# LSTM with a residual add: other sizes and places for GpSimd's copies of weights, states and inputs

### What does this kernel compute?

```python
def _lstm(x, h0, Wx, Wh, b):           # x: (8, 256, 256), h0: (8, 256), Wx and Wh: (256, 1024)
    xW = jnp.einsum('ntd,dk->ntk', x, Wx) + b
    def step(carry, xw_t):
        prev_h, prev_c = carry
        a = xw_t + prev_h @ Wh
        i = sigmoid(a[:, :H]); f = sigmoid(a[:, H:2*H]); o = sigmoid(a[:, 2*H:3*H])
        g = tanh(a[:, 3*H:])
        next_c = f * prev_c + i * g
        next_h = o * jnp.tanh(next_c)
        return (next_h, next_c), next_h
    ...                                # scanned over the 256 time steps
y = x + lstm(x, cond, Wx, Wh, b)       # float32 throughout
```

### Which lines change?

In place of two one-piece buffers, filled one in each step, there is one buffer `wx_pair` with both halves c of a piece; GpSimd fills it in even steps with one instruction of 256 columns, after a wait until the last product that used it is done. The h of each step is copied to the history in the step after it, both halves in one instruction. The turned input is moved in two halves, in the last step of a block (c = 0) and in the second step of the next (c = 1), where it was moved whole in the block's first step. `piece_go` now comes from the memset in every step. The counts of the semaphores follow.

```diff
--- before.py
+++ after.py
@@ -61,7 +61,8 @@
 
         wx = sb("wx", [P, NC, 4 * HID])
         wh = sb("wh", [P, NC, 4 * HID])
-        wx_piece = [sb(f"wx_piece{s}", [P, P]) for s in range(BODY)]
+
+        wx_pair = sb("wx_pair", [P, NC, P])
         b_in = sb("b_in", [NM, P])
         bias = sb("bias", [P, NM])
         ident = sb("ident", [P, P])
@@ -234,42 +235,46 @@
             for tile in (xproj_first, *xproj):
                 nc.gpsimd.memset(tile[:, :, :], 0.0).then_inc(pads_set, 1)
 
-            def keep_h(group):
-                for c in range(NC):
-                    pool.wait_ge(h_ready[c], BODY * (group + 1) + 1)
-                blk, at = divmod(BODY * group - LEAD, BLOCK)
+            def keep_h(t):
+                blk, at = divmod(t - LEAD, BLOCK)
                 if at == 0 and blk < NBLK - 1:
                     pool.wait_ge(h_turned, blk + 1)
-                for c in range(NC):
-                    new = h[:, c, 0:KEPT:KEPT // BODY, :]
-                    if blk < NBLK - 1:
-                        last = nc.gpsimd.tensor_copy(hist[:, :, c, :, at:at + BODY], new.rearrange("p t (q e) -> p q e t", q=NQ))
-                    else:
-                        last = nc.gpsimd.tensor_copy(hist_last[:, c, :, at:at + BODY], new.rearrange("p t n -> p n t"))
-                last.then_inc(hist_ready, 1)
+                new = h[:, :, place(t), :]
+                if blk < NBLK - 1:
+                    done = nc.gpsimd.tensor_copy(hist[:, :, :, :, at].rearrange("p q c e -> p c q e"),
+                                                 new.rearrange("p c (q e) -> p c q e", q=NQ))
+                else:
+                    done = nc.gpsimd.tensor_copy(hist_last[:, :, :, at], new)
+                done.then_inc(hist_ready, 1)
+
+            def move_xT(c, count):
+                pool.wait_ge(xT_set, count)
+                nc.gpsimd.tensor_copy(xT[:, :, c, :], xT_next[:, :, c, :]).then_inc(xT_moved, 1)
 
             for c in range(NC):
                 pool.wait_ge(wx_loaded[c], 16)
             for t in range(T):
 
                 pool.wait_ge(h_ready[1], t + 1)
-                if t and t % BODY == 0:
-                    keep_h(t // BODY - 1)
-                if t % BLOCK == 0 and 0 < t < T - BLOCK:
+                if t:
+                    keep_h(t - 1)
+                blk, at = divmod(t, BLOCK)
+                if at % NC == 0:
+
                     pool.wait_ge(piece_done, NM + t)
-                    pool.wait_ge(xT_set, t // BLOCK + 1)
-                    nc.gpsimd.tensor_copy(xT[:, :, :, :], xT_next[:, :, :, :]).then_inc(xT_moved, 1)
-                m, c = divmod(t % (NM * NC), NC)
-                copied = nc.gpsimd.tensor_copy(wx_piece[t % BODY][:, :], wx[:, c, P * m:P * (m + 1)])
-                if t % NC == 0:
+                    nc.gpsimd.tensor_copy(wx_pair[:, :, :], wx[:, :, P * (at // NC):P * (at // NC + 1)])
 
                     pool.wait_ge(xproj_ready, BLOCK + t)
                     if t == 0:
                         pool.wait_ge(xT_set, 1)
-                    nc.gpsimd.memset(signal[:, t:t + 1], 0.0).then_inc(piece_go, 1)
-                else:
-                    copied.then_inc(piece_go, 1)
-            keep_h(T // BODY - 1)
+                elif at == BLOCK - 1 and blk + 2 < NBLK:
+                    pool.wait_ge(piece_done, NM + t)
+                    move_xT(0, blk + 2)
+                elif at == 1 and 0 < blk and blk + 1 < NBLK:
+                    move_xT(1, blk + 1)
+                nc.gpsimd.memset(signal[:, t:t + 1], 0.0).then_inc(piece_go, 1)
+            pool.wait_ge(h_ready[1], T + 1)
+            keep_h(T - 1)
 
         @block.scalar
         def _(act):
@@ -357,11 +362,11 @@
             def turn_x(blk):
                 dve.wait_ge(rows_loaded[blk % 4], 16 * PARTS * (blk // 4 + 1))
                 if blk > 3:
-                    dve.wait_ge(xT_moved, blk - 3)
+                    dve.wait_ge(xT_moved, NC * (blk - 3))
                 nc.vector.transpose(squares(xT_next[:, :, :, :]), squares(rows[:, blk, :, :, :])).then_inc(xT_set, 1)
 
             def turn_h(blk):
-                dve.wait_ge(hist_ready, (BLOCK * blk + LEAD) // BODY)
+                dve.wait_ge(hist_ready, BLOCK * blk + LEAD)
                 nc.vector.transpose(squares(h_rows[:, :, :, :]), hist[:, :, :, :, :].rearrange("p q c e t -> p (q c e t)")
                                     ).then_inc(h_turned, 1)
 
@@ -383,9 +388,9 @@
 
                 def hidden(c):
                     dve.wait_ge(factors_ready[c], t + 1)
-                    if t % BODY == 0 and t > 0:
-
-                        dve.wait_ge(hist_ready, t // BODY)
+                    if t >= BODY:
+
+                        dve.wait_ge(hist_ready, t + 1 - BODY)
                     nc.vector.tensor_tensor(h[:, c, place(t), :], o_gate[:, c, :], tanh_c[:, c, :], ALU.mult
                                             ).then_inc(h_ready[c], 1)
 
@@ -490,7 +495,7 @@
 
                 c = s % NC
                 pe.wait_ge(piece_go, t + (s + 1))
-                last = nc.tensor.matmul(proj_ps[:, 0:P], wx_piece[s][:, :], xT[:, :, c, :], start=(c == 0), stop=(c == NC - 1),
+                last = nc.tensor.matmul(proj_ps[:, 0:P], wx_pair[:, s, :], xT[:, :, c, :], start=(c == 0), stop=(c == NC - 1),
                                         skip_group_check=True)
                 last.then_inc(piece_done, 1)
 
@@ -534,7 +539,7 @@
             with pe.Fori(0, T, BODY) as t:
                 for s in range(BODY):
                     step(t, s)
-            pe.wait_ge(hist_ready, T // BODY)
+            pe.wait_ge(hist_ready, T)
             for c in range(NC):
                 last = nc.tensor.transpose(turn_ps[0:N * REST, P * c:P * (c + 1)],
                                            hist_last[:, c, :, :].rearrange("p n t -> p (n t)"), ident[:, :])
```

### Where does the old version spend its time?

How to read it: one execution, slowest core, us unless ns; L and a number is a source line. 1 busy time by engine, 2 the same in 40 slices (tenths; PEclk the granted TensorE clock), 3 DMA queues, 4 the chain that set the end, 5 groups by cost and what they waited for, 6 DMA issues and landing times.

```text
span 484.4 us, 73427 instructions
## 1 busy us (share of the span) xinstructions
PE 471.4 (97%) x33339; PEld 409.9 (85%) x33339; DVE 318.8 (66%) x1734; ACT 332.0 (69%) x2565; POOL 129.2 (27%) x666
## 2 busy tenths in 40 slices
PE   7799999999999999999999999999999999999995
PEld 6688888888888888888888888888888888888884
DVE  1576766666666676766667666666766667676664
ACT  1576777777777777777777777776777777777674
POOL 5122222232222222222222222222222222222221
PEclk8999999999999999999999999999999999999999
DMA  6000010000000000000000000000000000000000
GB/s 200 9 10 13 11 16 14 10 10 10 9 12 9 10 10 11 9 10 10 11 10 10 11 8 10 10 10 11 10 10 9 10 9 8 11 0 10 11 5 15
DMA packets 41182, 7.16 MB, mean 15 GB/s; under 512 B 40124, under 2 KB 40620, under 8 KB 41132
## 3 DMA queue, kind: packets, MB, share of 16 engines
q1 hardware_dynamic: 40612, 5.07, 6.7%
q10 hardware_dynamic: 520, 1.66, 1.0%
HBM read 4.60 MB, written 2.10 MB: 14 GB/s over the span
## 4 chain that ended last, share of the span: by engine, by line
PE 90%; ACT 3%; DVE 2%; DMA 2%; issue 1%; POOL 0%; ACTq 0%; SPq 0%; POOLq 0%; DVEq 0%
PE gates_ps L460 69%; PE proj_ps L493 21%; DMA wx<-in_L_cond_Wx_dram 1%; DMA x_rows<-in_x_dram 1%; ACT tanh_c L308 1%; ACT f_gate L296 1%; DVE scan L377 1%; DVE h L389 1%; DVE states L381 1%; ACT scan L300 0%; ACT o_gate L304 0%; ACTq L276 0%; PE gates_ps L524 0%; ACT gates_ps L289 0%; ACT xproj_first L319 0%
## 5 line engine op out<-in xcount | busy, mean ns | idle before, releaser
L460 PEld LDWEIGHTS gates_ps<-h,wh 128*32 128x32 f32 x32768 | 323.5, 109 | 53.0 <-DVE h L389 49.7
L460 PE MATMUL gates_ps<-h,wh 128*32 128x32 f32 (+1 forms) x32768 | 352.1, 193 | 4.2 <-issue 1.5
L296 ACT ACTIVATE f_gate<-gates_ps 128x8 f32<-128x8 f32 x512 | 91.0, 178 | 130.3 <-PE gates_ps L460 130.3
L493 PE MATMUL proj_ps<-xT,wx_piece 128*128 128x128 f32 x512 | 125.0, 326 | 0.7 <-POOL signal L269 0.5
L263 POOL COPY wx_piece<-wx 128x128 f32<-128x128 f32 x256 | 78.1, 305 | 137.2 <-DVE h L389 136.3
L377 DVE TENSOR_TENSOR scan<-f_gate,states 128x8 f32<-128x8 f32 x256 | 45.7, 178 | 95.8 <-ACT f_gate L296 95.8
L300 ACT ACTIVATE scan<-gates_ps 128x16 f32<-128x16 f32 x512 | 99.0, 193 | 3.6 <-PE gates_ps L460 0.2
L389 DVE TENSOR_TENSOR h<-o_gate,tanh_c 128x8 f32<-128x8 f32 x512 | 85.9, 168 | 23.7 <-ACT o_gate L304 0.2
L289 ACT COPY gates_ps<-xproj 128x48 f32<-128x48 f32 x472 | 96.9, 205 | 0.0
L246 POOL COPY hist<-h 128x16 f32<-128x16 f32 x244 | 41.7, 201 | 197.0 <-DVE h L389 196.7
L493 PEld LDWEIGHTS proj_ps<-xT,wx_piece 128*128 128x128 f32 x512 | 76.1, 188 | 12.1 <-POOL signal L269 1.0
(11 more groups left out here) (52 smaller groups left out, 58.4 us busy)
## 6 DMA issues: line engine op xcount, KB each, us to landing
rows<-in_x_dram SPq DMA_DIRECT2D x240, 8.0 KB, 1.7
out_dram<-rows SPq DMA_DIRECT2D x240, 8.0 KB
wx<-in_L_cond_Wx_dram ACTq DMA_DIRECT2D x2, 512.0 KB, 5.3
wh<-in_L_cond_Wh_dram ACTq DMA_DIRECT2D x1, 512.0 KB, 6.5
wh<-in_L_cond_Wh_dram SPq DMA_DIRECT2D x1, 512.0 KB, 4.6
rows<-in_x_dram SPq DMA_DIRECT2D x16, 2.0 KB
out_dram<-rows SPq DMA_DIRECT2D x16, 2.0 KB
rows<-in_x_dram SPq DMA_DIRECT2D x16, 6.0 KB
```

The costliest lines, as they stand in the source:

```text
L296: nc.scalar.activation(f_gate[:, c:c + 1, :], preact(t, 2 * c, 1), ACT.Sigmoid).then_inc(f_ready[c], 1)
L460: last = nc.tensor.matmul(gates_ps[U * a:U * (a + 1), bank, at:at + N * (z1 - z0)], wh[:, c, col:col + U], h[:, c, z0:z1, :].rearrange("p ...
L493: last = nc.tensor.matmul(proj_ps[:, 0:P], wx_piece[s][:, :], xT[:, :, c, :], start=(c == 0), stop=(c == NC - 1), skip_group_check=True)
```

### How long did it take before?

| | |
|---|---|
| median of 3 runs | 486.88 us (486.2 to 487.56) |
| profiled execution: its own time, its span | 486.52 us, 484.4 us |
| mean granted TensorE clock | 0.994 |
| busy: TensorE matmul, weight load | 471.4 us (97%), 409.9 us (85%) |
| busy: VectorE, ScalarE, GpSimd | 318.8 us (66%), 332.0 us (69%), 129.2 us (27%) |
| TensorE, weight load waiting for h | 49.7 us in 253 waits |
| TensorE, weight load of L493 waiting for GpSimd's signal | 1.0 us in 3 waits |

### What was predicted before the run?

The prediction took the recurrence through TensorE and VectorE to bound the kernel, with GpSimd beside it while its signal is in time. Its terms: 486.9 - 2.2 - 0.1 - 0.2 = 484.4 us, range 482.8 to 486.5 us.

### Faster or slower?

New time over old: 0.9942, so faster.

| | before | after |
|---|---|---|
| median of 7 runs | 487.37 us (486.20 to 488.77) | 484.44 us (483.49 to 485.52) |
| ratio after / before, 95% interval | | 0.9942 (0.9924 to 0.9961) |
| profiled execution: time, span | 486.52, 484.4 us | 485.14, 483.3 us |
| eight first steps, start of step 0's scan to that of step 8 | 16.05 us | 17.23 us |
| steps 8 to 255, between the same instructions | 445.61 us | 443.52 us |

The changed kernel is 0.4 to 0.8% faster: 2.9 us by the medians. The two profiled executions lie only 1.4 us apart, because in the one of after TensorE's granted clock is 0.59 on average from 20 to 24 us, so 1.2 us are lost in steps 2 to 4. (In the one of before the clock is lower earlier, 0.79 on average from 8 to 16 us, ahead of the steps.) The clock of the two is the same from step 8 on, and there, in 247 steps, the changed kernel is 2.09 us shorter.

The account below looks back on a forecast made before the run.

Parts of the forecast that it names:

- What bounds the kernel: All steps: the recurrence bounds, 1.80 us an ordinary step; GpSimd has 0.34 us in hand in an ordinary even step.
- the signal is late, TensorE waits 0.20 us for it: First step of a block: the whole-input move delays GpSimd's signal, so the step takes 1.99 us, 0.19 over ordinary.
- 2.2 us for the boundaries: First steps of 14 blocks: moving xT in halves in odd steps gains 2.2 us; 2.7 at 0.19 each.
- a few tenths more: GpSimd's copy ends earlier in the step, before VectorE's small operations on the chain; counted as 0.2 us gained.
- The last h copy: On the end's path: the final copy of h is shorter by about 0.1 us.
- The copy of both pieces: Even steps: copying both Wx pieces takes about 0.40 us, like the xT move; the signal comes no later than before.
- The way to the other side: All 256 steps: GpSimd beside VectorE adds 0.02 us each, ending at 489.5 us; chance 0.08 of over 0.3% slower.

Follow-up runs that it names:

- all but the pair: The changed kernel with one piece of Wx copied in each step instead of both in even steps: 484.96 us, ratio to before 0.9952 (0.9931 to 0.9974).
- the halves alone: The kernel before with only the turned input's move changed, to two half moves in odd steps: 484.93 us, ratio to before 0.9983 (0.9965 to 1.0001).

### Why was the prediction right in its time and, for the most part, wrong in its cause?

**What bounds the kernel: right.** The loop from h over TensorE, ScalarE and VectorE back to h sets the end, 1.79 us a step in both kernels. GpSimd lost 13 us of busy time (129.2 to 116.3) and its ordinary steps brought nothing.

**The main cause of the gain.** The kernel became 2.9 us faster (ratio 0.9942, interval 0.9924 to 0.9961). In the traces 2.6 us were gained at two places of the block of 16 steps, its boundary and its step 6; longer steps elsewhere took 0.5 us back. Of the 2.6 us, 2.0 have this cause: GpSimd's copies out of SBUF no longer hold VectorE's product f x c, which reads both inputs from SBUF. Before, it took 0.25 to 0.26 us instead of 0.17 in eleven of the 14 steps in which the whole turned input was copied, and 0.40 us in a twelfth; in step 6 of a block it took 0.20 to 0.21, because the copies of h began 0.05 us later there and the copy of Wx behind them ended 0.19 us into the product. These blocks lost 0.11 to 0.12 us at the boundary (0.26 in the twelfth), 0.03 of it by the scan behind the product, and 0.03 in step 6. With the change the product takes 0.17 us, in one case 0.18, in all 256 steps. With a spare copy put beside the product in every even step it was held to the copy's end, 0.39 us, and the kernel took 513.9 us; with a memset of the same tile in the same place it took 483.7 us. So it is GpSimd's reading, not its work, that holds VectorE.

**The predicted mechanism, "the signal is late, TensorE waits 0.20 us for it": wrong for 12 of 14 blocks.** It was read from one block, that of step 96, and only the block of step 16 was like it. There GpSimd's copies of h had been slow (0.54 us where 0.34 is ordinary) or had begun 0.35 us late, so the move of the input began too late to hold the product and made the signal 0.27 and 0.41 us late; these steps were 0.20 and 0.35 us longer, 0.55 us of the 2.6. (The scan behind the product was held there too, by 0.08 and 0.23 us, which is less.) In a usual block the signal was late by 0.06 us. A kernel in which only the signal was held back, by 0.19 us in every even step, lost 0.12 us in each of them and took 498.4 us; so the first 0.07 us of lateness are free, and a usual block paid nothing for it. The mark in the trace is the weight load: it still waited 0.24 us for h behind the usual boundary step, and not at all after a signal that really was late. Putting the whole move back into the changed kernel, where the signal was in time, cost 2.7 us in steps 8 to 255 all the same.

**The size: near, and in part by luck.** I counted 2.2 us for the boundaries, from one reading of 0.19 and one nearer 0.1. The count of all blocks is 2.1 us, so the number held although three quarters of it had another cause. What the prediction called "a few tenths more", GpSimd's copy ending before VectorE's small operations, was the right mechanism in step 6 and brought 0.5 us; it deserved the place of the main term. The last h copy gave 0.15 us for 0.1 forecast (the tail went from 6.28 to 6.13 us). The longer steps elsewhere, 0.5 us more than before, stood in no term. This leaves 2.2 us; the rest of the 2.9 us is inside the interval of the measurement (1.9 to 3.7 us), and nothing in the traces claims it. That the time itself came to 484.44 us for 484.4 forecast is luck: the forecast took 2.5 us from a median of 486.9 us, the measurement 2.9 us from one of 487.4.

**The copy of both pieces: right.** 0.41 us for 0.40 forecast, and the signal of an even step ends 0.83 us after the gates' start where it ended at 0.97. The pair copy ends just when the product starts. That is not as close as it looks: in an ordinary even step before, the copy of Wx ended 0.13 us into the product, and the product kept its 0.17 us:
```profile
205.38 0.30 POOL L263 COPY wx_piece<-wx 128x128 f32<-128x128 f32 x1
...
205.55 0.17 DVE L377 TENSOR_TENSOR scan<-f_gate,states 128x8 f32<-128x8 f32 x1 [0.24 <-ACT f_gate L296]
```

**The way to the other side, "GpSimd works beside VectorE in every step": did not come.** GpSimd waited 24.5 us in 15 steps for the turn of the history, and those steps stayed at 1.79 us; the copy-out of the projection kept its 450 ns (452). But a danger of this kind is real, with another partner: a pair copy that ended more than 0.15 us later would hold the product, as it did in the kernel with the whole move put back.

On the rule behind this: the Trainium skill, page "SBUF — State Buffer", section "Who interferes with whom", says that a VectorE instruction with two SBUF inputs contends with a GpSimd instruction that reads SBUF, not with one that only writes it. This case's traces agree: 0.39 us beside a copy and 0.17 beside a memset. The second half's product, which takes one input from PSUM, took 0.13 us beside a copy of a Wx piece (0.14 is its mean). The same section says that the order of issue decides who blocks, and, of VectorE's two-port modes, that the other one is fully blocked. Here the traces agree in part. A product that began 0.04 us ahead of the move, in the block of step 96, kept its 0.17 us, but the move behind it was not lengthened either (0.40 us), and a product behind a copy overlaps the copy's last 0.15 us at no cost.

### What carries over to other kernels?

Look at more than one instance of a periodic event before taking a mechanism from it: print the time of every step by its place in the period, and the usual case and the exception separate at once. When a small VectorE instruction on the critical chain reads two tiles in SBUF, GpSimd's copies have to end before it would (here up to 0.15 us into its 0.17 did no harm) or begin after it; a mean that is 6 ns too long (178 for 172) is enough to point to it. Where two waits end close together, look which one is still being waited for when the next stage starts: only that one sets the time.

### What was not expected of the hardware?

- A product of 8 columns (0.17 us alone) that met a copy of GpSimd in progress ended about 0.02 us after that copy, whatever the copy's length: 184 products in the traces of all eight kernels, at 0.20 to 0.41 us, 0.016 to 0.027 us behind the copy. If the copy ended earlier than 0.15 us into the product, nothing was lost: some 300 products with such an overlap stayed at 0.17 us. A copy that began 0.01 us or more after the product did not hold it (13 cases).
- A few steps are longer at fixed places: 0.23 us before step 73, 0.14 us before each of steps 169 and 238, in the changed kernel and in three others near it (the move put back, the extra memset, all but the pair), within 0.01 us. The kernel before and the one with the halves alone have theirs elsewhere (both 0.23 us before step 143); 0.16 us before step 242 is in both groups. At step 73 VectorE started h 0.21 us after its inputs were there. The traces hold one hint: all these but step 242, and the late or slow copies of h ahead of the late signals too, have within 1 us a packet of the DMA queue that the profile calls "instruction", which carries only some 50 packets behind 25 us. That is a meeting in time; no run shows that it is the cause.
